# P.V in two halves of 512 queries, with moving operands of up to 512 columns

## What was changed

The transposed blocks of a head get a place each (36 instead of 14 pairs), ordered so that the blocks of one key block lie side by side. `values` now computes a half of 512 queries: 12 groups of three matmuls a head, 512, 384, 256 or 128 columns wide, in place of 20 groups of 256 or 128. The second half runs in steps 0, 1 and 2 of the next pass, the first half in steps 5 and 6. QKV rows 0 to 5 stay in steps 0 to 2; row 6 is alone in step 3 and row 7 in step 4. Within a head pass, y's second half leaves PSUM in step 3, behind the exponentials' copy on ScalarE and behind the scores' minimum on VectorE; the sums of squares stay in step 3, and what uses them moves to step 4. Eight small tiles of the router share memory with `flat`.

```diff
 
-        PAIR_AT = [8, 0, 8, 0]
-        pT_hi = sb("pT_hi", [P, 14, 2 * P], F32R)
-        pT_lo = sb("pT_lo", [P, 14, 2 * P], F32R)
+        NB = TB * (TB + 1) // 2
+        pT_hi = sb("pT_hi", [P, NB, P], F32R)
+        pT_lo = sb("pT_lo", [P, NB, P], F32R)
...
-        def pair_part(pT, t, b0, nb):
-
-            at = PAIR_AT[t // 2] + b0
-            return pT[:, at:at + nb, (t % 2) * P:(t % 2 + 1) * P]
+        def chunk_part(pT, t, c):
+
+            if t < HB:
+                first, step, n = t + 1, HB + 1, t + 1
+            elif c == 0:
+                first, step, n = NB - HB * HB + t - HB, HB, HB
+            else:
+                first, step, n = (HB + 1) * (TB - 1 - t), HB + 2, t - HB + 1
+            return pT[:, first:first + step * (n - 1) + 1:step, :]
+
+        def block_at(t, c, nb, b):
+
+            return nb - 1 - b if c else b
+
+        def moving_part(pT, half, s):
+
+            if half == 0:
+                first, n = (HB + 2) * s + 1, HB - s
+            elif s < HB:
+                first, n = NB - HB * HB + HB * s, HB
+            else:
+                first, n = (HB + 1) * (TB - 1 - s), TB - s
+            return pT[:, first:first + n, :].rearrange("p b k -> p (b k)")
...
+        QKV_AT = [(0, 1), (2, 3), (4, 5), (6,), (7,)]
+
+        def rows_at(t, place):
+
+            return QKV_AT[t][place:place + 1] if t < len(QKV_AT) else ()
+
+        def values_at(attention, t):
+
+            if attention:
+                return {0: (0, 1), 1: (2, 3), 2: (4, 5, 6, 7)}.get(t, ())
+            return {0: (0, 1, 2, 3), 1: (4, 5, 6, 7)}.get(t, ())
+
+        def y_step(attention):
+
+            return 3 if attention else 2
+
         def projections_at(attention, t):
 
             if attention:
@@ -294,7 +330,7 @@
 
         def qk_bank(attention, which):
 
-            return 0 if attention else which
+            return 1 - which if attention else which
...
                 for c, (b0, nb) in enumerate(CHUNKS[t]):
                     ch = NCH * i + FIRST[t] + c
                     act.wait_ge(s_pt, ch + 1)
-                    act.activation(pair_part(pT_hi, t, b0, nb), chunk_bank(t, c, nb), ACT.Copy).then_inc(s_pthi, 1)
+                    act.activation(chunk_part(pT_hi, t, c), chunk_bank(t, c, nb), ACT.Copy).then_inc(s_pthi, 1)
 
...
@@ -639,8 +675,11 @@
                         qk_rsqrt(n, 0)
                     if att:
                         pt_hi(i, t)
-                    if nxt and t < HB:
-                        qkv_row(n, 2 * t)
+                    if prev and att and t == y_step(att):
+                        y_hi(i - 1, 1)
+                    if nxt:
+                        for tb in rows_at(t, 0):
+                            qkv_row(n, tb)
                     if att and t < 2:
                         dst, pos, scale = ((kT_hi, KB, k_scale), (qT_hi, QB, q_scale))[t]
                         x_hi(xuse(i, pos), 1, half_of(dst, par, 1), scale)
...
-                    if nxt and t == 4:
+                    if nxt and t == 5:
                         act.wait_ge(s_row, TB * (n + 1))
                         act.activation(v_hi[:, 1 - par, :, :], qkv[:, :, 2 * D:3 * D], ACT.Copy).then_inc(s_vhi, 1)
                     if att and t < TB - 3:
                         exp(i, par, t + 2)
                     if att and t == TB - 2:
                         exp(i, par, t + 1)
-                    if nxt and t < HB:
-                        qkv_row(n, 2 * t + 1)
+                    if nxt:
+                        for tb in rows_at(t, 1):
+                            qkv_row(n, tb)
...
                     if att and t == 7:
@@ -671,9 +711,9 @@
                         act.activation(wp_hi[:, :], wpraw[:, 1 - par, :], ACT.Copy).then_inc(s_wphi, 1)
                     if nxt and att and t == 2:
                         qk_rsqrt(n, 0)
-                    if prev and t == 2:
+                    if prev and not att and t == y_step(att):
                         y_hi(i - 1, 1)
-                    if prev and att and t == 3:
+                    if prev and att and t == 4:
                         y_rsqrt(i - 1, 0, slice(0, TB))
                     if prev and not att and t in (2, 3):
                         y_rsqrt(i - 1, t - 2, half_blocks(t - 2))
...
@@ -977,9 +1017,9 @@
                         qk_sum(n, 0)
                     if prev and not att and t == 2:
                         y_norm(i - 1, 1 - par, 0, (0,), True)
-                    if prev and t == 2:
+                    if prev and t == y_step(att):
                         y_lo(i - 1, 1)
-                    if prev and att and t == 3:
+                    if prev and att and t == 4:
                         y_norm(i - 1, 1 - par, 0, (0, 1), False)
...
@@ -1147,32 +1187,31 @@
                 for c, (b0, nb) in enumerate(CHUNKS[t]):
                     need(pe, s_ptlo, NCH * i + FIRST[t] + c - 1)
                     for b in range(nb):
-                        last = pe.transpose(ps[:, PT_BANK + (FIRST[t] + c) % 2, b * P:(b + 1) * P],
+                        to = block_at(t, c, nb, b)
+                        last = pe.transpose(ps[:, PT_BANK + (FIRST[t] + c) % 2, to * P:(to + 1) * P],
                                             srow[:, (ROW_AT[t] + b0 + b) * P:(ROW_AT[t] + b0 + b + 1) * P],
                                             ident[:, :])
                     last.then_inc(s_pt, 1)
...
-            def values(i, par, u, part, has_next=True):
-
-                if part == 0:
-                    if u == 0:
+            def values(i, par, half, blocks, has_next=True):
+
+                if blocks[0] == 0:
+                    if half == 0:
                         pe.wait_ge(s_vlo, i + 1)
-                        pe.wait_ge(s_xlo, xuse(i, QB) + 1)
-                    if u == 2:
-
-                        pe.wait_ge(s_xlo, xuse(i, QA) + 1 if has_next else xuse(i, QB) + 1)
+                        pe.wait_ge(s_xlo, xuse(i, KA if has_next else QB) + 1)
+                    else:
+                        pe.wait_ge(s_xlo, xuse(i, QA if has_next else QB) + 1)
                         need(pe, s_yt, i)
-                    t = 2 * u + 1
+                    t = HB * (half + 1) - 1
                     pe.wait_ge(s_ptlo, NCH * i + FIRST[t] + len(CHUNKS[t]))
-                blocks = 2 * u + 2
-                for s in range(part * (u + 1), (part + 1) * (u + 1)):
-                    first = P if s == blocks - 1 else 0
-                    out_ = ps[:, Y_BANK[u // 2], (u % 2) * 2 * P + first:(u % 2 + 1) * 2 * P]
+                end = HB * (half + 1)
+                for s in blocks:
+                    out_ = ps[:, Y_BANK[half], max(0, s - HB * half) * P:]
                     for m, (a, b) in enumerate(((v_hi, pT_hi), (v_hi, pT_lo), (v_lo, pT_hi))):
-                        last = pe.matmul(out_, a[:, par, s, :], b[:, PAIR_AT[u] + s, first:],
-                                         start=s == 0 and m == 0, stop=s == blocks - 1 and m == 2,
+                        last = pe.matmul(out_, a[:, par, s, :], moving_part(b, half, s),
+                                         start=s == 0 and m == 0, stop=s == end - 1 and m == 2,
                                          skip_group_check=True)
-                if u % 2 and part:
+                if blocks[-1] == end - 1:
                     last.then_inc(s_pv, 1)
...
@@ -1223,14 +1262,15 @@
                         transpose_p(i, t)
                     if att and t < TB - 2:
                         score(i, par, t + 2)
-                    if nxt and t < HB:
-                        project_qkv(n, 2 * t)
+                    if nxt:
+                        for tb in rows_at(t, 0):
+                            project_qkv(n, tb)
...
                     if nxt and t in qk_steps(att):
-                        if prev and t == 4:
+                        if prev and t == 5:
                             pe.wait_ge(s_yt, i)
                         which = qk_steps(att).index(t)
...
-                    if prev and t < 2:
-                        values(i - 1, 1 - par, 3, t)
-                    if att and t > 1:
-                        values(i, par, (t - 2) // 2, t % 2, nxt)
-                    if nxt and t < HB:
-                        project_qkv(n, 2 * t + 1)
+                    if prev and values_at(att, t):
+                        values(i - 1, 1 - par, 1, values_at(att, t), att)
+                    if att and t in (5, 6):
+                        values(i, par, 0, (0,) if t == 5 else (1, 2, 3), nxt)
+                    if nxt:
+                        for tb in rows_at(t, 1):
+                            project_qkv(n, tb)
                     if prev and t == 3:
                         for half in ((0, 1) if att else (1,)):
                             sum_squares(i - 1, half, not att)
```

(11 more changed lines are left out.)

## The program it belongs to

```python
q, k, v = (x @ Wq), (x @ Wk), (x @ Wv)          # 16 heads of 128
q, k = rmsnorm(q, q_rms_w), rmsnorm(k, k_rms_w)
scores = einsum('bthd,bshd->bhts', q, k) / sqrt(128) - dist * slope[head]
attn = softmax(where(causal, scores, -inf))      # 1024 x 1024, lower triangle
y = rmsnorm(einsum('bhts,bshd->bhtd', attn, v), subln_w)
x = x + y.reshape(T, 2048) @ Wproj
```

## Baseline

| | before |
|---|---|
| median of 3 runs | 750.45 us |
| span of the profiled execution | 750.6 us |
| PE busy | 708.4 us, 94% |
| DVE, ACT busy | 494.5 us (66%), 459.4 us (61%) |
| share of PE in the chain that ended last | 84% |
| P.V (L1172), 256 columns, 768 matmuls | 0.12 us from one start to the next |
| P.V (L1172), 128 columns, 192 matmuls | 0.06, 0.11, 0.11 us from start to start in a group of three |
| the matmul behind such a group (384 columns) | 0.24 us to the next start, 0.17 elsewhere |
| 326.76 to 359.15 us, step 1 of one head to step 1 of the next | 32.39 us |
| PE busy and granted clock from 366 to 600 us | 234.00 of 234.00 us, clock 1.00 |

### Profiler output for the unedited kernel

How to read it: one execution, slowest core, us unless ns; L and a number is a source line. 1 busy time by engine, 2 the same in 40 slices (tenths; PEclk the granted TensorE clock), 3 DMA queues, 4 the chain that set the end, 5 groups by cost and what they waited for, 6 DMA issues and landing times.

```text
span 750.6 us, 14007 instructions
## 1 busy us (share of the span) xinstructions
PE 708.4 (94%) x4748; PEld 660.6 (88%) x4748; DVE 494.5 (66%) x1168; ACT 459.4 (61%) x1024; POOL 249.6 (33%) x156
## 2 busy tenths in 40 slices
PE   3899987999999999999999999999999999689997
PEld 2688876889999999999999999999999998668886
DVE  6856774466675756758485675847667585676665
ACT  5433364576686767767677676767768674544332
POOL 6300005345443533535344444534534330200000
PEclk9999997899999999999999999999999998999999
DMA  6100000000010000000000000000000000100000
GB/s 193 55 1 21 1 1 21 1 22 8 22 29 9 21 7 21 7 28 21 7 21 7 21 24 11 21 7 21 7 1 6 9 1 0 45 1 1 1 29 28
DMA packets 11392, 14.24 MB, mean 19 GB/s; under 512 B 1528, under 2 KB 8792, under 8 KB 11360
## 3 DMA queue, kind: packets, MB, share of 16 engines
q1 hardware_dynamic: 11360, 13.82, 6.0%
HBM read 12.72 MB, written 1.05 MB: 18 GB/s over the span
## 4 chain that ended last, share of the span: by engine, by line
PE 84%; DVE 8%; ACT 4%; issue 2%; POOL 1%; DMA 0%; DVEq 0%; ACTq 0%
PE ps L1140 18%; PE ps L1172 13%; PE ps L1121 13%; PE ps L1037 11%; PE ps L1150 8%; PE ps L1085 6%; PE ps L1214 5%; PE ps L1195 4%; PE ps L1186 4%; PE ps L1073 1%; DVE srow L723 1%; DVE bn L707 1%; DVE pT_lo L834 1%; DVE pT_lo L903 1%; DVE x L947 1%
## 5 line engine op out<-in xcount | busy, mean ns | idle before, releaser
L903 DVE TENSOR_TENSOR pT_lo<-ps,pT_hi 128x512 fp32r<-128x512 f32 (+1 forms) x192 | 101.7, 550 | 95.4 <-ACT pT_hi L598 95.4
L422 POOL TENSOR_TENSOR sq<-qkv 128x1024 f32<-128x1024 f32 x32 | 60.6, 1894 | 208.0 <-ACT qkv L592 208.0
L585 ACT ACTIVATE srow<-srow,neg_max 128x128 f32<-128x128 f32 (+7 forms) x128 | 98.9, 773 | 33.1 <-DVE neg_max L892 33.0
L592 ACT ACTIVATE qkv<-ps 128x384 f32<-128x384 f32 x128 | 62.5, 488 | 91.7 <-PE ps L1140 89.7
L1121 PE MATMUL ps<-kT,qT_hi 128*128 128x512 f32 (+3 forms) x384 | 111.2, 371 | 3.9 <-DVE qT_lo L908 2.8
L892 DVE CUSTOM_DVE_ANT_0 srow<-ps,alibi 128x128 f32<-128x128 f32 (+7 forms) x128 | 96.2, 752 | 6.7 <-issue 6.5
L598 ACT ACTIVATE pT_hi<-ps 128x512 fp32r<-128x512 f32 (+1 forms) x192 | 86.4, 485 | 11.1 <-PE ps L1150 10.2
L1140 PE MATMUL ps<-w_hi,xT_hi 128*128 128x384 f32 x256 | 90.7, 354 | 1.4 <-DVE xT_lo L731 1.4
L1172 PE MATMUL ps<-pT_hi,v_hi 128*128 128x256 f32 x320 | 90.0, 281 | 1.5 <-DVE pT_lo L903 1.5
L1172 PE MATMUL ps<-pT_lo,v_hi 128*128 128x256 f32 x320 | 90.0, 281 | 0.0
L1172 PE MATMUL ps<-pT_hi,v_lo 128*128 128x256 f32 x320 | 89.9, 281 | 0.0
(11 more groups left out here) (150 smaller groups left out, 1733.9 us busy)
## 6 DMA issues: line engine op xcount, KB each, us to landing
raw<-w_qkv SPq DMA_DIRECT2D x16, 384.0 KB, 3.0
raw<-w_proj SPq DMA_DIRECT2D x16, 128.0 KB, 2.0
raw<-w_down SPq DMA_DIRECT2D x2, 768.0 KB, 6.5
x<-x_in SPq DMA_DIRECT2D x2, 512.0 KB, 4.0
out<-x SPq DMA_DIRECT2D x2, 512.0 KB, 2.9
srow<-w_up_a SPq DMA_DIRECT2D x1, 792.0 KB, 5.1
alibi<-w_up_b SPq DMA_DIRECT2D x1, 792.0 KB, 6.7
raw<-w_down SPq DMA_DIRECT2D x2, 24.0 KB, 6.6
```

The lines of the kernel that those rows point to most:

```text
L422: pool.tensor_tensor(sq[:, :, :], qk, qk, ALU.mult).then_inc(s_sq, 1)
L585: act.activation(row, row, ACT.Exp, bias=neg_max[:, par, t:t + 1], scale=-1.0, accum_out=row_sum[:, par, t:t + 1]).then_inc(s_exp, 1)
L592: act.activation(qkv[:, tb, :], ps[:, M_BANK + tb % 2, 0:3 * D], ACT.Copy).then_inc(s_row, 1)
L903: dve.tensor_tensor(pair_part(pT_lo, t, b0, nb), chunk_bank(t, c, nb), pair_part(pT_hi, t, b0, nb).bitcast(F32), ALU.subtract).then_inc(s_ ...
```

## Timing with the edit

Slower: a run takes 7.6% more time than it did.

The changed kernel took 808.92 us (median of 5 runs, 804.66 to 810.53) against 750.85 us before: a ratio of 1.0764, 95% interval 1.0736 to 1.0793. It is 58 us slower.

What follows compares the result with a forecast made beforehand. TensorE was taken as the bound, busy at full clock from 366 to 600 us. 750 - 7 (P.V) + 24 (pause) + 2 (later y factor) is 769, less 4 absorbed: 765 us, 8 chances in 10 between 750 and 776.

Steps and rivals of the forecast that it cites:

- the side: Whole kernel: slower by over 0.2%, chance 0.79; faster by over 0.2% 0.15, within 0.2% 0.06.
- full clock: From 366 to 600 us TensorE was taken as busy throughout at full clock; no term for a lower clock.
- The pause ahead of the sums of squares: Step 3: TensorE waits for y_lo about 1.6 us a head, in 15 heads 24 us.
- The gain of P.V: P.V matmuls: two 128-column groups a head instead of four save 0.45 us a head, 7 us in all.
- the later y factor: Step 4: it holds up the added projections behind another exponential; 2 us allowed.
- waits that others would absorb: Waits elsewhere may absorb some of the sum, about 0.25 us a head: 4 us taken off.

## Looking back

### Why the prediction was right about the side and wrong about the size

The prediction was 765 us, between 750 and 776; the kernel took 808.92 us against 750.85. The side was right, the size too small by a factor of four (14 us forecast, 58 measured).

**The main cause.** The change took 1.4 us of TensorE's work out of step 3 and at the same time made y leave PSUM later and its factor (the reciprocal root that normalises y, from its sums of squares) come a step later. A head at full clock grew from 32.39 to 35.24 us, 37 us over 13 heads. With QKV row 7 and the copy of y put back where they were, and P.V still by halves, the kernel took 759.95 us, a head 33.12 us, without a fall of the clock in these heads: 49 of the 58 us belong to these two moves. With row 7 alone put back it took 779.72 us, with the y copy alone 773.01 us.

**The pause ahead of the sums of squares: right, mechanism and size.** I had TensorE ready 2.55 us into step 3, the low part of y (y_lo) ready at 4.2 us and a wait of 1.6 us a head. Measured: ready at 2.55, y_lo from 3.13 to about 3.9, the sums of squares at 3.93, a pause of 1.38 us, 1.21 of it put down to y_lo.

**The gain of P.V: right in kind, a little large.** I had 0.45 us a head and said that it came from two 128-column groups fewer and almost none of it from width; by the terms of my own sum the groups are 0.31 of it and the width 0.14. Summed from the timelines, P.V with what it delays went from about 7.2 to 6.8 us a head, 0.4 us. A 512-column matmul took 0.23 us from start to start and a 256-column one 0.12. The Trainium skill, page "TensorE: Matmul & The Clock Gate", section "Back-to-back issue gap", gives the isolated spacing at full clock as columns / 2.4 ns plus 2.5 ns. By it two of 256 cost 2.5 ns more than one of 512, an estimate of 0.06 us a head for 24 matmuls fewer. The trace agrees that width is worth next to nothing, though its spacings are longer (233 and 119 ns against 216 and 109).

**The step that failed: the later y factor was given 2 us in all, and 4 us were taken off for waits that others would absorb.** The first is the term of the sum that was mis-sized: I priced it as one more exponential in step 4, and its gap alone measured 0.60 us a head, 8 us over 13 heads. Nothing was absorbed: the pause came in full in every head. Row 7's matmuls in step 4 stand ahead of the transposes of K, and VectorE takes K's low part ahead of y's norm; so the norm came 5.65 us behind the sums of squares. It comes 4.1 us behind them with row 7 in step 3, and came 0.17 us behind them before the change. ScalarE's Ln and Exp, the added projection, the low part and the 1024-wide minimum follow in VectorE's order, then qT_lo, and TensorE stood 0.60 us in step 6 for it. With either of the two moves undone that wait was gone (2.7 and 2.8 us in the whole kernel against 8.9). From the kernel with neither move, row 7 alone adds 13 us, the late y alone 20 us, and both 49 us. A head at full clock grows by 0.68, 0.55 and 2.12 us.

**What was not in the sum: step 7 without P.V.** A group of 512 queries can only start when all four of its row blocks are transposed. The old pairs let the third pair run in steps 6 and 7 while VectorE made the low part of the last row block. Now TensorE stood 0.58 us ahead of step 0 for it in every head, 7.5 us over 13 heads, and in step 0 its first QKV weight load waited 0.25 us for a residual add of VectorE; step 0 took 4.96 us against 4.63. With both other moves undone these waits stayed, a third of 0.31 us ahead of step 7 came to them, and the kernel took 759.95 us, a head 33.12 us against 32.39 before. What of this is P.V itself and what the copy of v, which had moved to step 5 with it, no run separates. Spreading the first half's P.V into step 7, together with an earlier copy of v, gave 769.45 us: y's first half then came later.

**What was not in the sum: the clock.** I assumed full clock, as before the change. Behind the start of the sums of squares the granted clock fell to 1.2 GHz for 3 to 4 us in 8 of 13 heads, at 1.3 to 1.5 us each (one twice as long): 13 us. Before the change there was no such fall in these heads, and none with both moves undone. The cause of a single fall stays open. Filling the pause does not end the falls: with 1.04 us of it filled by repeated matmuls 8 of 13 heads still had one, at 804.28 us. Wider sums of squares don't either: over 64 columns in place of one it was 7 of 13, at 805.40 us. Both at once were not run. All kernels with falls in these heads had TensorE wait for y_lo ahead of the sums; the kernels in which it did not wait there had none. Waits elsewhere alone don't bring them: with row 7 alone put back and with both put back TensorE waited as long for pT_lo and qT_lo (7.5 and 2.7 us in all), and 5 heads and none had a fall. But the wait's length does not order them: 0.43 us went with 2 falls, 0.16 us with 5 in one kernel and 8 in another. These counts are from one execution each. The Trainium skill, page "TensorE: Matmul & The Clock Gate", section "What's actually happening", says that the clock follows how busy the engine has been recently and that the gate's timing doesn't start with the kernel. That agrees with heads that wait alike (1.21 or 1.22 us ahead of the sums) and of which only 8 of 13 have a fall.

### What to carry to other kernels

When one engine sets the pace, its instruction order is also the cover for the other engines' latency: before moving work, list for each step how long that engine works and when what it waits for is ready, and follow what stands behind a delayed result in the other engine's order to the end of the pass. Here a move that shortened a step and one that delayed its input cost more together than one by one (49 us against 13 and 20). Merging small groups of matmuls into wide ones raises the number of inputs that must be ready before the first can start: here it saved 0.4 us a head and left an uncovered wait of 0.58 us.

### What the runs showed of the hardware

- Work put into a pause did not keep the clock up: 6 more matmuls of 384 columns ahead of the sums of squares left 8 of 13 heads with a fall to 1.2 GHz.
- One fall to 1.2 GHz for 3 to 4 us made a head of the changed kernel 1.3 to 1.5 us longer, and 1.2 to 1.6 us over all the kernels.
- 16 matmuls with 1 moving column took 1.80 us to the instruction behind them, and 16 with 64 columns 1.84 us.
- Behind a wait the first matmuls took about 0.1 us longer: the 16 sums of squares took 1.80 us to the next start against 1.70 where TensorE did not wait, and three score matmuls of 128 columns 0.39 us against 0.29.
